# Node degrees of a graph layer: from TensorE matmuls to a VectorE count turned by small transfers

## The diff under test

VectorE compares the codes themselves, one step per partition, with 1 and 2, and sums over the edges. The counts then lie with one step per partition; two transfers of 120 single elements turn them into rows, VectorE scans those, and two more transfers turn the scanned rows back into columns. All four are issued by SyncE, in one queue with the loads and stores of the output, whose order is rewritten. The slot plane of `tabs` goes. The zeroing of the sums in memory, one transfer before, becomes three, issued during the first three groups. The maximum and the reciprocal of a group's degrees move behind the first and second batch of the next group.

```diff
-    tabs = sb("tabs", [EC, 2, 4, G, 2], F16)
+    tabs = sb("tabs", [EC, 2, 3, G, 2], F16)
-    slot_oh = sb("slot_oh", [EC, WIN, G], F16)
+    slot_is = sb("slot_is", [G, WIN, EC], F16)
+    slot_n = sb("slot_n", [G, 2, WIN], F32)
+    slot_t = sb("slot_t", [WIN, 2, G], F32)
+    deg_rows = sb("deg_rows", [G, 2, WIN], F32)
...
 # SyncE
-            load_out(0)
-            load_out(1)
+            def turn_counts(g):
+                sp.wait_ge(slots_counted, g + 1)
+                for q in range(WIN):
+                    sp.dma_start(slot_t[q:q + 1, g % 2, :], slot_n[:, g % 2, q:q + 1]).then_inc(counts_turned, 16)
+
+            def turn_degs(g):
+                sp.wait_ge(deg_scanned, g + 1)
+                if g >= 2:
+                    sp.wait_ge(deg_max_done, g - 1)
+                for q in range(WIN):
+                    sp.dma_start(deg_rows[:, g % 2, q:q + 1], deg_scan[q:q + 1, g % 2, :]).then_inc(degs_turned, 16)
+
+                for g in range(NG):
+                    turn_counts(g)
+                    for j in range(STREAMED):
+                        if g == OB_GROUP[j] + 3:
+                            load_out(j)
+                    turn_degs(g)
+                    if g < 3:
+                        zero_rows(g)
+                    for j in range(STREAMED):
+                        if g == OB_GROUP[j] + 5 and g < NG - 1:
+                            store_out(j)
+            for j in range(STREAMED, STREAMED + 2):
+                load_out(j)
             for j in range(NOB):
-                store_out(j)
-                if j + 2 < NOB:
-                    load_out(j + 2)
+                if OB_GROUP[j] + 5 >= NG - 1:
+                    store_out(j)
+                    if STREAMED + 2 <= j + 3 < NOB:
+                        load_out(j + 3)
...
 # ScalarE
-                    act.wait_ge(slot_ready, g - 1)
-                act.activation(tabs[:, g % 2, :, :, :], p_tabs.unsqueeze(3).to_broadcast([EC, 4, G, 2]), ACT.Copy).then_inc(tabs_ready, 1)
+                act.activation(tabs[:, g % 2, :, :, :], p_tabs.unsqueeze(3).to_broadcast([EC, 3, G, 2]), ACT.Copy).then_inc(tabs_ready, 1)
...
 # VectorE
+            def see_slots(g):
+                v.wait_ge(slots_ready, g + 1)
+                for q in range(WIN):
+                    last = v.tensor_scalar(slot_is[:, q, :], codes[:, :], q + 1.0, None, ALU.is_equal)
+                last.then_inc(slots_seen, 1)
+
+            def count_slots(g):
+                v.wait_ge(slots_seen, g + 1)
+                v.tensor_reduce(slot_n[:, g % 2, :], slot_is[:, :, :], mybir.AxisListType.X, ALU.add).then_inc(slots_counted, 1)
+
             def scan_deg(g):
-                v.wait_ge(deg_mm, g + 1)
+                v.wait_ge(counts_turned, 16 * WIN * (g + 1))
...
-                v.tensor_tensor_scan(deg_scan[:, g % 2, :], same_win[0:WIN, g * G:(g + 1) * G], p_deg,
+                v.tensor_tensor_scan(deg_scan[:, g % 2, :], same_win[0:WIN, g * G:(g + 1) * G], slot_t[:, g % 2, :],
...
-                if g >= 1:
-                    v.wait_ge(deg_mm, g)
-                for q in range(WIN):
-                    last = v.tensor_scalar(slot_oh[:, q, :], tabs[:, par, 3, :, 0], q + 1.0, None, ALU.is_equal)
-                last.then_inc(slot_ready, 1)
+                see_slots(g)
                 digits(g)
-                if g >= 1:
-                    invert_deg(g - 1)
+                count_slots(g)
                 v.wait_ge(halves_ready, g + 1)
                 for b in range(batches):
                     onehots(g, b, min(BS, steps - b * BS))
+                    if b == 0 and g >= 1:
+                        max_deg(g - 1)
+                    if b == 1 and g >= 1:
+                        invert_deg(g - 1)
...
-                    if b == min(2, batches - 1):
+                    if b == (5 if g == 0 else min(3, batches - 1)):
                         scan_deg(g)
...
-                    if b == batches - 1:
-                        max_deg(g)
...
 # TensorE
-                pe.matmul(p_tabs[:, 2, :], codes[:, :], ident16[:, :], start=False, stop=True)
-                pe.matmul(p_tabs[:, 3, :], codes[:, :], ident16[:, :], start=True, stop=True).then_inc(tabs_mm, 1)
+                pe.matmul(p_tabs[:, 2, :], codes[:, :], ident16[:, :], start=False, stop=True).then_inc(tabs_mm, 1)
...
-                for r in range(WIN):
-                    mm = pe.matmul(p_deg, slot_sel[:, r, :], slot_oh[:, r, :], start=(r == 0), stop=(r == WIN - 1))
-                mm.then_inc(deg_mm, 1)
-
-            def turn_degs(g):
-                pe.wait_ge(deg_scanned, g + 1)
-                pe.transpose(p_degr, deg_scan[:, g % 2, :], ident[0:WIN, 0:WIN]).then_inc(degr_mm, 1)
```

More of the change, by code:

```diff
@@ L88, in build_layer @@
     SELF_FROM = 3
+    ZT = -(-NT // 3)
     x_f32 = sb("x_f32", [NP, NT, D], F32)
@@ L188, in build_layer @@
     cell_src = sb("cell_src", [EC, MC], F32)
-    slot_sel = sb("slot_sel", [EC, WIN, WIN], F16)
-    slot_src = sb("slot_src", [EC, WIN, WIN], F32)
     before_last = sb("before_last", [CP, 1], I32)
@@ L223, in build_layer @@
     p_degs = ps("p_degs", [128, 512])
-    p_tabs = p_misc[0:EC, 0:4 * G].rearrange("p (c k) -> p c k", c=4)
-    p_deg = p_degs[0:WIN, 0:G]
-    p_degr = p_degs[0:G, 384:384 + WIN]
+    p_tabs = p_misc[0:EC, 0:3 * G].rearrange("p (c k) -> p c k", c=3)
     p_turned = p_misc[:, 0:256]
@@ L297, in build_layer @@
     sums_ready = sem("sums_ready")
-    slot_ready = sem("slot_ready")
-    deg_mm = sem("deg_mm")
+    slots_seen = sem("slots_seen")
+    slots_counted = sem("slots_counted")
+    counts_turned = sem("counts_turned")
     deg_scanned = sem("deg_scanned")
-    degr_mm = sem("degr_mm")
+    degs_turned = sem("degs_turned")
     deg_max_done = sem("deg_max_done")
@@ L387, in _, with zero_rows @@
             sp.wait_ge(zero_ready, 1)
-            for p, t, part in node_tiles(agg_nodes, 0, NT):
-                sp.dma_start(part, zero_row[p, :].unsqueeze(1).to_broadcast([p.stop - p.start, t.stop - t.start, D])).then_inc(zeroed, 16)
+            def zero_rows(q):
+                t0 = ZT * q
+                for p, t, part in node_tiles(agg_nodes, t0, min(ZT, NT - t0)):
+                    sp.dma_start(part, zero_row[p, :].unsqueeze(1).to_broadcast([p.stop - p.start, t.stop - t.start, D])).then_inc(zeroed, 16)
             def load_out(j):
@@ L405, in store_out @@
                     sp.dma_start(part, o_in[p, slot(j), t, :]).then_inc(stored[slot(j)], 16)
-            load_out(0)
-            load_out(1)
+            def turn_counts(g):
[8 more added lines that the diff above has]
+                    sp.dma_start(deg_rows[:, g % 2, q:q + 1], deg_scan[q:q + 1, g % 2, :]).then_inc(degs_turned, 16)
+            with nc.allow_non_contiguous_dma(reason="one element per step"):
+                for g in range(NG):
[11 more added lines that the diff above has]
+                load_out(j)
             for j in range(NOB):
-                store_out(j)
-                if j + 2 < NOB:
-                    load_out(j + 2)
+                if OB_GROUP[j] + 5 >= NG - 1:
+                    store_out(j)
+                    if STREAMED + 2 <= j + 3 < NOB:
+                        load_out(j + 3)
             for r in range(OSLOTS):
@@ L423, in _ @@
             nc.gpsimd.iota(step_no[:, :], [[G, NG]], base=0, channel_multiplier=1, allow_small_or_imprecise_dtypes=True).then_inc(iotas, 1)
-            nc.gpsimd.iota(slot_src[:, :, :], [[1, WIN], [-1, WIN]], base=0, channel_multiplier=0, allow_small_or_imprecise_dtypes=True).then_inc(iotas, 1)
             nc.gpsimd.iota(iota_low[:, :], [[1, LOW]], base=0, channel_multiplier=0, allow_small_or_imprecise_dtypes=True).then_inc(iotas, 1)
@@ L461, in _ @@
                     gp.wait_ge(nodes_ready, 1)
-                    gp.wait_ge(zeroed, landed(0, NT))
+                    gp.wait_ge(zeroed, sum(landed(t0, min(ZT, NT - t0)) for t0 in range(0, NT, ZT)))
                 group(g)
@@ L479, in make_slots @@
                 act.wait_ge(left_ready, g + 1)
+                if g >= 1:
+                    act.wait_ge(slots_counted, g)
                 act.activation(codes[:, :], slots_left[:, :], ACT.Relu, scale=-1.0, bias=slot_max[:, :]).then_inc(slots_ready, 1)
@@ L682, in _ @@
             v.memset(head_end, 0.0).then_inc(rows_padded, 1)
-            v.wait_ge(iotas, 8)
+            v.wait_ge(iotas, 7)
             v.tensor_copy(iota_k[:, :], iota_g[:, :])
@@ L690, in _ @@
             v.tensor_scalar(next_group[:, :], diff[0:G, 0:G], float(1 - G), None, ALU.is_equal)
-            v.tensor_scalar(slot_sel[:, :, :], slot_src[:, :, :], 0.0, None, ALU.is_equal)
             v.tensor_scalar(iota_cell[:, :], cell_src[:, :], 1.0 / SLOT_STEP, None, ALU.mult)
@@ L855, in scan_deg @@
                 if g >= 2:
-                    v.wait_ge(degr_mm, g - 1)
-                v.tensor_tensor_scan(deg_scan[:, g % 2, :], same_win[0:WIN, g * G:(g + 1) * G], p_deg,
```

(15 more changed lines are left out.)

## What the kernel has to compute

```python
h = jnp.maximum(_layernorm(x), 0.0)
msg = jnp.einsum('ed,fd->ef', h[src], W_msg)
agg = jax.ops.segment_sum(msg, dst, num_segments=N)
deg = jax.ops.segment_sum(jnp.ones_like(dst, dtype=x.dtype), dst, num_segments=N)
agg = agg / jnp.maximum(deg, 1.0)[:, None]
out = jax.nn.relu(jnp.einsum('nd,fd->nf', h, W_self) + b_self + agg)
out = (out - mean(out)) * rsqrt(var(out) + 1e-5) * gamma + beta   # per node
return x + out
```

## Baseline

| | before |
|---|---|
| time, median of 3 | 788.17 us (787.67 to 788.7) |
| the profiled execution | 789.33 us, span 787.5 us |
| TensorE matmul (PE) busy | 708.2 us, 90% of the span |
| VectorE (DVE) busy | 715.5 us, 91% |
| ScalarE (ACT) busy | 604.1 us, 77% |
| GpSimd (POOL) busy | 185.0 us, 23% |
| DMA share of 16 engines, queue q1 (loads, stores) | 8.0% |

### Its profile

The page is one execution under the profiler, slowest core; times in us unless marked ns, Lnnn a source line. Parts: engine busy times, 40 slices in busy tenths (PEclk is TensorE's granted clock), DMA queues, the critical chain, the costliest instruction groups (busy, mean ns, idle before and its releaser), DMA issues.

```text
span 787.5 us, 21932 instructions
## 1 busy us (share of the span) xinstructions
PE 708.2 (90%) x9331; PEld 648.7 (82%) x9331; DVE 715.5 (91%) x1225; ACT 604.1 (77%) x863; POOL 185.0 (23%) x94
## 2 busy tenths in 40 slices
PE   1137899999999999999999999999999999999992
PEld 1126899999999999999999888898989888989881
DVE  5898998888888888789999999999999999999946
ACT  5598777777777777788788788887878888878741
POOL 1120233333333332222321111231132212210010
PEclk9999999999999999999999999999999999999996
DMA  8580000000000000000001010101010101011002
GB/s 224 151 254 16 9 16 13 12 12 13 13 13 13 13 13 17 14 14 14 27 22 41 14 45 22 33 28 36 14 41 15 46 25 30 28 35 34 14 16 66
DMA packets 31314, 29.06 MB, mean 37 GB/s; under 512 B 2458, under 2 KB 28283, under 8 KB 30991
## 3 DMA queue, kind: packets, MB, share of 16 engines
q1 hardware_dynamic: 26974, 17.91, 8.0%
q0 software_dynamic: 3840, 9.22, 4.1%
q10 hardware_dynamic: 405, 0.54, 0.2%
HBM read 15.74 MB, written 13.56 MB: 37 GB/s over the span
## 4 chain that ended last, share of the span: by engine, by line
PE 51%; DVE 29%; ACT 11%; issue 5%; DMA 3%; SPq 0%; POOLq 0%; DVEq 0%; ACTq 0%
PE p_main L1052 28%; PE p_cnt L1042 16%; DVE oh_cell L906 10%; ACT slab L612 6%; DVE oh_pairs L903 5%; DVE low_oh L891 5%; DVE high_oh L889 3%; PE p_misc L1092 2%; ACT o_in L535 2%; DVE stats L659 1%; PE p_main L1073 1%; ACT h_f L501 1%; ACT tabs L487 1%; DMA h_f<-in_dst 1%; DVE o_in L845 1%
## 5 line engine op out<-in xcount | busy, mean ns | idle before, releaser
L612 ACT ACTIVATE slab<-p_cnt 128x980 f16<-128x980 f32 x473 | 464.0, 990 | 145.5 <-PE p_cnt L1042 139.7
L1052 PE MATMUL p_main<-slab,h_hi 128*128 128x240 f16 (+1 forms) x1960 | 422.4, 264 | 0.8 <-ACT rows L545 0.8
L1052 PE MATMUL p_main<-slab,h_lo 128*128 128x240 f16 (+1 forms) x1960 | 422.3, 264 | 0.0
L1042 PE MATMUL p_cnt<-oh_cell,oh_pairs 125*128 125x98 f16 x4730 | 290.3, 209 | 39.7 <-DVE oh_cell L906 30.9
L1042 PEld LDWEIGHTS p_cnt<-oh_cell,oh_pairs 125*128 125x128 fp8e4 x4730 | 256.0, 99 | 55.6 <-DVE oh_cell L906 39.6
L906 DVE TENSOR_TENSOR oh_cell<-iota_cell,tabs 125x1960 f16<-125x1960 f16 (+1 forms) x237 | 276.3, 1166 | 0.0
L1052 PEld LDWEIGHTS p_main<-slab,h_hi 128*128 128x128 f16 x1960 | 190.5, 97 | 9.2 <-issue 1.0
L1052 PEld LDWEIGHTS p_main<-slab,h_lo 128*128 128x128 f16 x1960 | 190.5, 97 | 8.1
L903 DVE TENSOR_TENSOR oh_pairs<-high_oh,low_oh 125x1280 uint16<-125x1280 uint16 (+1 forms) x237 | 191.4, 808 | 0.0
L435 POOL DMA_INDIRECT edge_rows<-chunk_rows,chunk_of x38 | 122.6, 3226 | 267.5 <-ACT tabs L487 218.0
L443 POOL DMA_INDIRECT agg_rows<-rows,row_of x40 | 58.0, 1451 | 307.4 <-ACT rows L545 307.4
(11 more groups left out here) (156 smaller groups left out, 375.4 us busy)
## 6 DMA issues: line engine op xcount, KB each, us to landing
agg_rows<-zero_row SPq DMA_DIRECT2D x1, 3072.0 KB
x_f<-in_x SPq DMA_DIRECT2D x4, 640.0 KB, 12.7
o_in<-agg_rows SPq DMA_DIRECT2D x10, 256.0 KB, 2.9
out<-o_in SPq DMA_DIRECT2D x10, 256.0 KB, 3.3
chunk_rows<-slab SPq DMA_DIRECT2D x1, 1956.2 KB
same_win<-cont_rows SPq DMA_DIRECT2D x1, 1200.0 KB, 5.7
h_f<-in_dst SPq DMA_DIRECT2D x1, 781.2 KB
h_f<-in_src SPq DMA_DIRECT2D x2, 390.6 KB
```

The costliest lines, as they stand in the source:

```text
L612: act.activation(slab[:, par, :, u * PS * WIN:(u + 1) * PS * WIN].rearrange("p t (b c) -> p b t c", b=2), p_cnt[:, u % 2, :, 0:US * MC].re ...
L1042: mm = pe.matmul(o, oh_part[:, r, k, :], oh_cell[:, r, k, :].rearrange("p (t r) -> p t r", r=WIN), start=(s == 0), stop=(s == US - 1), ski ...
L1052: mm = pe.matmul(p_main[:, par, 0:cols], (h_hi, h_lo)[part][:, a, :], slab[:, par, a, 0:cols], start=(m == 0), stop=(m == 2 * NT - 1))
```

## A guess before measuring

TensorE was taken to bound 100 to 380 us and VectorE the stretch from 380 us on. Gains of 7 us in the first and 4 us in the second led to 777 us, range 768 to 788 us.

## Measured

The kernel now needs 1.5% less time.

The changed kernel takes 776.09 us (median of 4, 775.65 to 777.6) against 788.43 us beside it: the ratio is 0.9846, with a 95% interval of 0.9827 to 0.9864, so 12.1 us less (12.3 us by the medians). The forecast was 777.0 us.

What follows compares the result with a forecast made beforehand.

Steps and rivals of the forecast that it cites:

- The stretch bound by TensorE: From 100 to 380 us: 0.41 us less TensorE work per group over 16.6 groups, so the stretch ends 7 us earlier.
- VectorE's head start in the later half: From 380 to 660 us: VectorE's scan, no longer waiting for TensorE, enters further ahead; 4 us more gained.
- VectorE as the limit in the later half: From 380 us on VectorE, busy 275.10 of 280 us, sets the pace; its added work costs 3 to 7 us.
- The sum over the slots: VectorE's new sum over 250 elements per group, estimated at 0.3 to 0.5 us from the 0.45 us scan.
- operands that leave PSUM: A little taken off VectorE's added sum, leaving 0.2 to 0.4 us net per group.
- The transfers: Columns of 120 single elements should land in about 3 us, covered by three to four batches of one-hots.
- the transfers would hold VectorE for 1 to 3 us in the first group: In the first group transfers queue behind packed rows and weights and may hold VectorE for 1 to 3 us.
- The forecast's price for late transfers: Strongest way to slower: VectorE waits about 0.6 us in each of 39 groups, 798 us; slower had chance 0.13.

## Looking back

### Why the prediction was right in its sum, and where it was not

**The main cause: TensorE's freed time.** The change took two matmuls, a transpose and a turning matmul out of every group. With only these put back in the changed kernel, as work that nothing reads, it took 788.9 us, the time of the kernel before (ratio 1.0, 0.9991 to 1.0009). So the whole measured gain of 12.1 us hangs on TensorE's time; all the rest of the change together brought nothing, within 0.7 us. In the profiled execution with TensorE's work put back, groups 0 to 18 took 1.7 us less than before and the end 1.7 us less, while groups 19 to 38, with VectorE's new work, took 4.2 us more. The three transfers for zeroing and the later place of the maximum and the reciprocal were not tried alone.

**The stretch bound by TensorE.** The forecast was that the two degree matmuls, the transpose and the turning matmul, 0.41 us per group, would end the stretch from 100 to 380 us 7 us earlier. The mechanism was right: a group fell from 18.84 to 18.39 us, 0.45 us, and groups 0 to 18 together gave 10.3 us. With TensorE's work put back they gave 1.7 us, so 8.6 us are TensorE's. Two sizes were off, and they nearly cancel. The forecast took a group to be 16.87 us long, from a place behind this stretch, and so counted 16.6 groups in it. Most groups there take 18.84 us, which makes 14.9 groups (280 / 18.84), and 14.9 x 0.45 us is 6.7 us. And the four durations left out their neighbours on the chain. Links of the chain in the kernel before, the matmul behind the transpose and the first turning matmul, behind the degree matmuls:

```profile
209.77 0.13 PE p_misc L1090
...
222.31 0.20 PE p_misc L1025
```

and the same two, in the other order, in the changed kernel:

```profile
197.77 0.06 PE p_misc L1062
...
203.72 0.21 PE p_misc L1114
```

The turning matmul's link fell by 0.14 us and the other one rose by 0.08 us: 0.41 + 0.14 - 0.08 = 0.47 us, close to the 0.45 us measured.

**The step that failed: 4 us more from VectorE's head start in the later half.** The forecast was that VectorE, no longer held by TensorE's degree matmuls, would enter the later half further ahead and keep that. From group 19 to 38 the kernel took 351.09 us before and 351.15 us after: nothing was gained. The head start was there, since VectorE began group 18 14.2 us earlier than before (362.23 against 376.46 us) and TensorE turned that group's codes 10.2 us earlier (359.48 against 369.7 us). But group 19 began only 10.7 us earlier: VectorE had waited 4.1 us for the first output load. The chain of waits shows what that load stood behind, TensorE's matmuls for the rows of sums, ScalarE's scaling, the scatter to memory and the load itself:

```profile
369.34 0.45 PE p_main L1097 x4
...
371.17 0.62 ACT rows L574 x2
...
372.74 3.16 DMA agg_rows<-rows,row_of
...
375.96 2.75 DMA o_in<-agg_rows
```

SyncE stood at this load for 8.0 us until the scatter had landed, so the new order of its queue did not delay it. Taking the wait away did not help: with the first load read from the input, without waiting for the sums, group 19 began 4.2 us earlier, but 3.2 us of it were gone by group 39, 2.28 us of them in one wait for ScalarE's square roots, and the time was 775.49 us, not distinguishable from 776.09 us. The steps of the output go to and fro between VectorE and ScalarE, and ScalarE takes them up between its copies of TensorE's counts; so here a head start over TensorE did not outlast them.

**VectorE as the limit in the later half, half right.** Forecast was that VectorE's added work would cost 3 to 7 us and that TensorE's relief would not count. With the sum made twice, groups 19 to 38 grew by 0.31 us each, 6.1 us in all, so VectorE's work is on the path. But with TensorE's work put back the same groups grew by 4.1 us, so TensorE's relief counts too. Of these 4.1 us, 1.5 us are the first two groups, in which TensorE had no idle time, 1.1 us the next two, in which its granted clock fell, and 1.5 us the later ones. VectorE's other steps also got shorter: over six groups of the later half the compares took 1.24 us instead of 1.55 us and the reciprocals 0.45 us instead of 0.72 us, each up to the next instruction, which makes some 2 us in 20 groups. By this estimate 6.1 - 4.1 - 2.0 us leave nothing, and the measured difference is 0.06 us.

**The sum over the slots** was estimated at 0.3 to 0.5 us; it took 0.40 us from start to end (0.32 us to the next instruction), where both compares of the same 250 elements took 0.29 us. The little that the forecast took off for operands that leave PSUM did not show: the scan's median was 450 ns before and 449 ns after. The Trainium skill, "VectorE: DVE Perf Modes", section "The perf-mode tier table", says that this reduction has the baseline mode alone in every type, while the compare's kind has faster ones. This trace agrees in direction, with 0.40 against 0.29 us.

**The transfers** were right: VectorE waited for none of the 160. In one group the sum ended at 562.83 us, SyncE issued its two transfers from 562.86 to 564.56 us, and the scan began at 570.17 us, straight behind a batch of one-hots. Timeline of SyncE's queue, then of VectorE:

```profile
562.86 1.70 SPq L414 DMA_DIRECT2D slot_t<-slot_n  x2
```

```profile
562.42 0.41 DVE L886 TENSOR_REDUCE slot_n<-slot_is 120x2 f32<-120x250 f16 x1
...
569.08 1.17 DVE L945 TENSOR_TENSOR oh_cell<-iota_cell,tabs 125x1960 f16<-125x1960 f16 x1
570.17 0.45 DVE L896 TENSOR_TENSOR_SCAN deg_scan<-same_win,deg_scan,slot_t 2x120 f32<-2x120 f16 x1
```

The four batches of one-hots between cover them: the trace's packet records have the last of these two transfers' packets done at 566.74 us, 3.9 us after the first issue and 3.4 us before the scan. That the transfers would hold VectorE for 1 to 3 us in the first group did not happen: its scan there, which stands behind the sixth batch, began without a wait. The packets of the whole run rose from 31314 to 52948, 135 for each transfer of 120 elements. The Trainium skill, "DMA: Bandwidth & Descriptors", section "Rules for kernel authors", says that a transfer without a contiguous last dimension becomes one descriptor per element. The count agrees with that, with 15 packets more per transfer. The queue's share of the DMA engines went from 8.0% to 9.7%, and no engine waited for it. The forecast's price for late transfers, 0.6 us in each of 39 groups, is 23 us; on top of 777 us that is 800 us, and not the 798 us that it gave.

**Two terms were missing.** At the start, VectorE's wait of 2.23 us for the degree matmuls of group 1 went; with TensorE's work put back, 1.7 us of gain up to group 18 remained, which this wait may explain; it was not tested alone. At the end, the change also put the rows of sums behind the third pair of the last group instead of behind its last: alone in the kernel before, this gave 1.5 us (0.7 to 2.2) and took away a wait of 2.36 us of ScalarE. The forecast was 7 us and 4 us; the profiled executions gave 8.6 us by TensorE's work up to group 18, 1.7 us by the rest there, nothing in the later half and 2.1 us at the end. That the two missing terms and the missing 4 us nearly cancel, so that 777 us came out 0.9 us from the measured time, is luck.

### What to carry to other kernels

When an engine is busy without a gap for hundreds of microseconds, count what a change takes off that engine; a wait of another engine for it need not be a gain: here 34.8 us of it turned up, in smaller part, at the next things that VectorE needed (20.1 us for free batches of one-hots, 4.1 us for the first output load), and VectorE was busy 10.7 us longer in the same stretch (255.83 instead of 245.16 us). Where two engines are both above 97%, work moved from one to the other can cost on the one what it saves on the other. Putting the removed work back, unread, is a clean way to see which side of such a move brought the time.

### What the runs showed of the hardware

Columns of 120 single elements, turned by transfers within on-chip memory, cost SyncE 0.81 us of issue each (median) and no engine a wait, at 160 of them in a run.

TensorE's clock fell once in the middle of a run, behind a gap in its work: in the execution with its work put back, TensorE was busy for 2.27 of 4.30 us from 428.5 us on, and over the next 4.80 us its granted clock had a mean of 0.64, between its levels of 1.2 and 2.4 GHz; nine product matmuls took 1.64 us instead of 0.93 us. A like gap does not always do this. In the kernel before, TensorE was busy for 2.19 of 4.30 us from 86.4 us on, and over the next 4.80 us its granted clock stayed at 1.00, the upper level. Stretches with length, busy time per engine (PE first), clock and DMA, first of that run, then of the kernel before:

```profile
428.50:432.80 4.30, 2.27 (x28) 1.93 (x26) 4.30 (x7) 2.39 (x4) 1.83 (x1) 1.00 0.02 0
432.80:437.60 4.80, 4.74 (x47) 3.97 (x47) 4.73 (x16) 3.54 (x5) 0.92 (x1) 0.64 0.10 22
```

```profile
86.40:90.70 4.30, 2.19 (x34) 1.88 (x31) 4.09 (x13) 3.11 (x5) 0.00 (x0) 1.00 0.00 0
90.70:95.50 4.80, 4.80 (x65) 4.36 (x66) 4.79 (x8) 3.14 (x4) 0.00 (x0) 1.00 0.01 3
```

What made the difference is not shown.
